# L0 cross-attention: averages in column tiles, scores in quarter tiles, key turns inside the steps; scan inputs as whole-array products

## The chip, the cores and the metric

The kernel runs on one core of one Trainium2 chip, as a single launch. The metric is the device time of that launch in microseconds, the median over runs. All tensors are 32-bit floats except a mask of bytes.

## What is computed

The reference is a network of four layers. Each has a cross-attention to a context, a second block (attention or a state-space scan) and a feed-forward block. B = 8 batches of S = 64 tokens (512 tokens), model width D = 256, context of 1601 tokens a batch. Two kinds of block matter here. The first is the cross-attention of layer L0:

```python
xn, ln = layernorm(x, ln_x_g, ln_x_b), layernorm(latents, ln_l_g, ln_l_b)
q = (ln @ Wq)                                    # 16 heads of 64
kv = concatenate([xn @ Wkv, ln @ Wkv], axis=1)   # 1601 + 64 = 1665 keys
qn, kn = rmsnorm(q, qn_g) * scale, rmsnorm(k, kn_g)   # over the 64 of a head
sim = where(padded_mask, einsum('bhid,bhjd->bhij', qn, kn), max_neg)
out = einsum('bhij,bhjd->bhid', softmax(sim), v)
return out @ Wout + bout
```

The second is the scan inside the L1 and L2 blocks that the kernel calls `mamba` (L1 twice, forwards and backwards with 512 channels; L2 once with 256):

```python
h = exp(dt * A) * h + dt * u * B      # over time, 16 states a channel
y = (h * C).sum(states) + u * D
```

## The kernel before, in words

Every engine has its own instruction list, written out by hand in order of issue. Semaphores carry the order between engines: TensorE (`@block.tensor`), VectorE (`vector`), ScalarE (`scalar`), GpSimd (`gpsimd`) and the DMA issuer SyncE (`sync`). Nothing plans or reorders the work; the order in a block's loop is the order on the engine.

**L0 cross-attention, `l0_xattn`, lines 748 to 1377.** 64 steps: 8 batches times 8 pairs of heads (`STEPS`, `NQ`). A step's keys are a tile of 128 features (two heads of 64) by 1665 keys, in two halves of 833 and 832 (`SPAN`). The values are never formed for all keys: the probabilities weigh the context itself (`mix`), and the value weights are applied to the small result (`apply_v`). The loop is software-pipelined: while step s is scored, keys for s + 1 are made and step s - 1 is weighed. For one step:

- `keys` (L1256) makes one half of the key features in two of the four banks `wide`. VectorE copies it out (`key_copy`, L961), ScalarE squares it (`key_square`, L1148), TensorE averages the squares with a 128x128 block matrix (`means`, L1263), which leaves each average on all 64 rows of its head. VectorE clamps (`key_clamp`, L966), ScalarE takes logarithm and exponential (`key_rnorm`, L1153, L1155), GpSimd multiplies the keys (`keys_normed`, L1084).
- `scores` (L1276) multiplies the keys with a query tile `qd` that holds zeros for the other head, so that the 128 output rows are 2 heads by 64 queries. VectorE adds the mask and takes the maximum (`score_max`, L976, L979), ScalarE takes the exponential of all 1665 columns with their sum (L1161).
- `turn_weights` (L1290) turns the probabilities in 14 tiles; ScalarE and VectorE copy them out (L1167, L986, L991). `mix` (L1304) multiplies each tile with its context tile, 14 products into one bank.
- `divide` (L1001), `turn_mixed` (L1311), `mixed_turned` (L1172), `apply_v` (L1320) and `keep_result` (L1006) finish the step.

At a new batch the context must be turned into features (`turn_keys`, L1240). That uses all four banks of `wide`, so no keys are made in the last step of a batch, and the pipeline starts again after it. The context of the next batch is normalised by VectorE in steps 1 to 4 of the batch (`ctx_stats`, `ctx_norm`, L886 to L901), then multiplied and shifted by GpSimd (`gains`, L1069, L1071).

**Scans, `mamba`.** A piece is one state for two tiles of 128 channels, 1024 columns. `state_input` (L2430) makes dt u B by multiplying the turned dt u with a diagonal matrix of B, VectorE scans (L2224), GpSimd multiplies with C (L2332), and `add_state` (L2450) sums into y. TensorE issues the input of piece p + 2 and then the addition of piece p. L1 has 64 pieces and L2 has 16. Both sorts of product use part of the array: the input tiles have 64 rows, the additions 64 rows and 64 columns. Position (row group, column group) follows from where the operands lie:

```python
last = nc.tensor.matmul(banks[:, i + r, c:c + S],
                        duT[d][r * S:(r + 1) * S, t, m * P:(m + 1) * P],
                        diag[r * S:(r + 1) * S, g % DIAG_RING, t, :], start=True, stop=True)
```

In the profile a matmul of 32-bit floats is recorded as two passes, so counts of L1256, L1304, L2430 and others are twice the number of matmuls; a turn (`transpose`) is one record. `R*C NxM` is the tile of the array (rows and columns) and the moving operand.

## Time and profile before

| | |
|---|---|
| runs | 3814.98, 3816.3, 3809.93 us; median 3814.98 |
| the profiled execution, own time | 3807.82 us |
| its span, first to last instruction | 3806.1 us |
| TensorE busy | 3305.7 us (87%) |
| VectorE, ScalarE, GpSimd busy | 1744.9 (46%), 1256.9 (33%), 706.9 us (19%) |
| mean granted clock of TensorE | 0.916 of 2.4 GHz |
| L0 cross-attention | about 20 to 1394 us |
| L1 scan, L2 scan | 2210 to 2400 us, 2986 to 3073 us |

The span is what the trace covers; the launch itself adds 1.7 us. The granted clock has two levels, 1.00 (2.4 GHz) and 0.50 (1.2 GHz). A matmul's recorded duration includes its run through the array, so consecutive matmuls overlap: time is read from the start of one group to the start of the next. The last 0.16 us of a row of matmuls at 1.00 is this tail.

### The profile page before, as it was taken

Reading aid. Unit: us, or ns where it says so; the run is one execution under the profiler, and the core shown is the slowest. Engines: PE = TensorE matmul, PEld = TensorE weight load, DVE = VectorE, ACT = ScalarE, POOL = GpSimd, SP = SyncE. Lnnn points to the kernel's source line nnn. Section 1 sums busy time; section 2 is a strip of 40 time slices with the busy share of each in tenths; the row PEclk is TensorE's granted clock in tenths of the full one; section 3 lists DMA queues with packets and bytes.
Section 4 is the critical chain, followed back from the end, with each engine's and each line's share of the span. In section 5 each row is a group of like instructions: output and inputs, shape, how many; then the busy total and the mean of one; then the engine's idle time right before and its main releaser. Section 6 shows DMA issues by size and latency. Waiting matters only on the chain. (4 is left out here: it accounts for less than half of the span.)

```text
span 3806.1 us, 43637 instructions
## 1 busy us (share of the span) xinstructions
PE 3305.7 (87%) x17548; PEld 2145.0 (56%) x17548; DVE 1744.9 (46%) x3610; ACT 1256.9 (33%) x1940; POOL 706.9 (19%) x338
## 2 busy tenths in 40 slices
PE   6999999999999986788888689899875889978865
PEld 3666666666666654445455366554443556667644
DVE  5545545455454434355455567434421420055544
ACT  3444444444444411144444365222211412111111
POOL 3423234232332200000000057200000210024300
PEclk9999999999999997899899899899987679989977
DMA  3000000000000001300100011111145121133100
GB/s 119 1 21 1 21 1 21 21 1 21 1 21 1 1 4 46 113 20 18 35 18 1 4 40 46 70 70 69 55 135 186 38 85 73 44 132 104 52 11 28
DMA packets 63495, 166.34 MB, mean 44 GB/s; under 512 B 3512, under 2 KB 44624, under 8 KB 60368
## 3 DMA queue, kind: packets, MB, share of 16 engines
q1 hardware_dynamic: 63312, 163.80, 12.4%
q8 instruction: 128, 2.10, 0.2%
q14 instruction: 55, 0.45, 0.0%
HBM read 162.64 MB, written 0.62 MB: 43 GB/s over the span
## 5 line engine op out<-in xcount | busy, mean ns | idle before, releaser
L1304 PE MATMUL L_xattn_bank<-L_xattn_keys_tok,L_xattn_probsT 128*128 128x256 f32 (+2 forms) x1792 | 409.8, 383 | 0.6 <-DVE L_xattn_probsT L991 0.6
L1084 POOL TENSOR_TENSOR L_xattn_k_normed<-L_xattn_k_normed,L_xattn_k_square 128x833 f32<-128x833 f32 (+1 forms) x128 | 248.6, 1961 | 871.0 <-ACT L_xattn_k_square L1155 871.0
L1256 PE MATMUL L_xattn_wide<-L_xattn_keys_feat,weights_a 128*128 128x512 f32 (+2 forms) x1024 | 383.0, 518 | 1.3 <-DVE L_xattn_keys_feat L956 1.3
L1304 PEld LDWEIGHTS L_xattn_bank<-L_xattn_keys_tok,L_xattn_probsT 128*128 128x128 f32 (+2 forms) x1792 | 334.8, 190 | 72.1 <-issue 21.2
L1256 PEld LDWEIGHTS L_xattn_wide<-L_xattn_keys_feat,weights_a 128*128 128x128 f32 x1024 | 185.1, 189 | 166.0 <-issue 140.7
L2815 PE MATMUL L_ffn_bank<-L_ffn_expert_w,L_ffn_hidden 128*128 128x256 f32 x928 | 227.0, 408 | 48.7 <-DVE L_ffn_hidden L2679 36.3
L961 DVE COPY L_xattn_k_normed<-L_xattn_wide 128x833 f32<-128x833 f32 (+1 forms) x128 | 131.3, 1026 | 259.6 <-PE L_xattn_wide L1256 259.6
L2815 PEld LDWEIGHTS L_ffn_bank<-L_ffn_expert_w,L_ffn_hidden 128*128 128x128 f32 x928 | 188.4, 205 | 98.0 <-DVE L_ffn_hidden L2679 38.7
L2224 DVE TENSOR_TENSOR_SCAN L_attn_state<-L_attn_decay,L_attn_banks 128x1024 f32<-128x1024 f32 x80 | 182.8, 2286 | 104.4 <-PE L_attn_banks L2430 104.4
L2430 PEld LDWEIGHTS L_attn_banks<-L_attn_B_diagonal,L_attn_dt_u_tok 64*128 64x128 f32 x2560 | 175.2, 216 | 77.5 <-issue 75.1
L1263 PE MATMUL L_xattn_wide<-L_xattn_k_square,const 128*128 128x512 f32 (+2 forms) x512 | 206.6, 526 | 6.3 <-ACT L_xattn_k_square L1148 6.3
L2332 POOL TENSOR_TENSOR L_attn_state<-L_attn_state,L_attn_C_rows 128x1024 f32<-128x1024 f32 x80 | 188.3, 2354 | 105.6 <-DVE L_attn_state L2224 105.5
L1510 DVE CUSTOM_DVE_ANT_0 L_xattn_scores<-L_xattn_banks,L_xattn_mask 128x512 f32<-128x512 f32 (+1 forms) x256 | 131.4, 570 | 162.2 <-issue 162.2
L1566 ACT ACTIVATE L_xattn_probsT<-L_xattn_banks 128x512 f32<-128x512 f32 (+1 forms) x208 | 122.6, 596 | 246.1 <-PE L_xattn_banks L1643 246.1
L2689 DVE SCALAR_TENSOR_TENSOR x_tok<-L_ffn_bank,L_ffn_combine_e,x_tok 128x256 f32<-128x256 f32 x100 | 41.5, 478 | 353.9 <-PE L_ffn_bank L2815 353.9
L2795 PE MATMUL L_ffn_wide<-z_feat,L_ffn_expert_w 128*128 128x512 f32 x432 | 192.1, 598 | 1.0 <-DVE L_ffn_combineT L2657 1.0
L1276 PE MATMUL L_xattn_wide<-L_xattn_k_normed,L_xattn_q_by_head 128*128 128x512 f32 (+2 forms) x512 | 189.8, 512 | 0.0
L2430 PE MATMUL L_attn_banks<-L_attn_B_diagonal,L_attn_dt_u_tok 64*128 64x64 f32 x2560 | 186.7, 304 | 3.5 <-ACT L_attn_B_diagonal L2286 3.5
L1148 ACT ACTIVATE L_xattn_k_square<-L_xattn_k_normed 128x833 f32<-128x833 f32 (+1 forms) x128 | 115.3, 901 | 220.9 <-DVE L_xattn_k_normed L961 220.9
L1643 PE MATMUL L_xattn_banks<-const,L_xattn_scores 128*128 128x128 f32 (+1 forms) x832 | 140.5, 297 | 45.8 <-DVE L_xattn_scores L1518 42.2
L966 DVE TENSOR_SCALAR L_xattn_k_square<-L_xattn_wide 128x833 f32<-128x833 f32 (+1 forms) x128 | 131.4, 1026 | 92.6 <-PE L_xattn_wide L1263 92.6
L976 DVE CUSTOM_DVE_ANT_0 L_xattn_scores<-L_xattn_wide,L_xattn_mask_row 128x833 f32<-128x833 f32 (+1 forms) x128 | 130.8, 1022 | 59.5 <-issue 59.5
(429 smaller groups left out, 5227.2 us busy)
## 6 DMA issues: line engine op xcount, KB each, us to landing
L_xattn_ctx_feat<-in_ctx_feat SPq DMA_DIRECT2D x24, 1601.0 KB, 10.0
L_ffn_expert_w<-in_x_L_ffn SPq DMA_DIRECT2D x9, 2568.0 KB, 9.0
L_ffn_expert_w<-in_x_L_ffn SPq DMA_DIRECT2D x8, 2052.0 KB, 8.5
L_xattn_keys_tok<-in_ctx_tok SPq DMA_DIRECT2D x8, 1536.0 KB
...
```

What stands on the lines that cost most here:

```text
L966: nc.vector.tensor_scalar(sq[:, a:a + n], ps, 1e-16, None, ALU.max).then_inc(k_clamped, 1)
L1084: nc.gpsimd.tensor_tensor(kn[:, s % 2, a:a + n], kn[:, s % 2, a:a + n], sq[:, a:a + n], ALU.mult).then_inc(kn_ready, 1)
L1256: last = nc.tensor.matmul(wide[:, 2 * h + c, 0:n], wk[:, k, p * P:(p + 1) * P], xnT[:, k, a:a + n], start=(k == 0), stop=(k == KT - 1))
L1263: last = nc.tensor.matmul(wide[:, 2 * h + c, 0:n], blk, sq[:, a:a + n], start=True, stop=True)
L1276: last = nc.tensor.matmul(wide[:, 2 * h + c, 0:n], qd[:, p, :, :].rearrange("p a s -> p (a s)"), kn[:, s % 2, a:a + n], start=True, stop=True)
L1304: last = nc.tensor.matmul(bS[:, 0:D], pT[0:r, t, :], xn[b % 2][0:r, t, :], start=(t == 0), stop=(t == TILES - 1))
L1643: last = nc.tensor.transpose(ps[0:r, 6 + t % 2, j * P:(j + 1) * P], sc[:, j, t * P:t * P + r], L.ident)
L2224: nc.vector.tensor_tensor_scan(h[:, p % RING, :, :, :, :].rearrange("p r j t s -> p (r j t s)"), dA[:, p % RING, :, :, :, :].rearrange("p ...
L2332: nc.gpsimd.tensor_tensor(state, state, C[:, g % C_RING, :, :].unsqueeze(2) .broadcast_to([P, 2, 2, NT * S]), ALU.mult).then_inc(hC_ready, 1)
L2430: last = nc.tensor.matmul(banks[:, i + r, c:c + S], duT[d][r * S:(r + 1) * S, t, m * P:(m + 1) * P], diag[r * S:(r + 1) * S, g % DIAG_RING ...
L2795: last = nc.tensor.matmul(slots[pair % 3][a], w1[:, k, c:c + P], L.zT[:, k, :], start=(k == 0), stop=(k == KT - 1))
L2815: last = nc.tensor.matmul(yps[:, t, :], hs[:, k, t * P:(t + 1) * P], w2[:, k, :], start=(k == 0), stop=(k == n_k - 1))
```

## The change

In the L0 cross-attention:

- The averages of the squares of a quarter of the keys each (417 columns, keys padded to 1668) go into one bank, as four column tiles with a 128x32 matrix `C_MEAN`. Clamp, logarithm and exponential then work on one tile `rk` of 417 columns. `spread` brings the factors back to 128 rows and four banks by four row tiles with `C_SPREAD`. The multiplication of the keys moves from GpSimd to VectorE.
- Scores come from the two heads' rows and two halves of the keys as four 64x64 tiles; `qd` goes. The output rows are now (key half, query), the banks (head, column). Each key half gets its own maximum. `swap_halves`, `compare_halves` and `weigh_halves` join the two softmax halves.
- The context lies in 14 tiles of 119 rows (54 + 64 in the last). `mix` is 28 matmuls in 64-wide column tiles; the sum over the key halves is in `turn_mixed`, a product with `L.fold`.
- `turn_keys` uses the two banks of the weight turns, a group at a time, in steps 5 and 6 of the batch before; the feature tiles are double. `ctx_norm` of the first half moves from step 3 to step 2, of the second from 4 to 3.

In `mamba`: the input uses 128x128 tiles with the whole diagonal, the state lies in time order instead of by halves of the batch pairs, and the store of the C rows is one DMA instead of two.

```diff
+    c[:, C_MEAN:C_MEAN + 32] = (r[:, None] // 64 == np.arange(32)[None, :] % 2) / 64.0
+    c[:, C_SPREAD:C_SPREAD + P] = r[:, None] % 32 == r[None, :] // 64
+    c[r, C_SWAP + (r + 64) % P] = 1
...
+                def key_clamp(s):
+                    dve.wait_ge(k_meaned, s + 1)
+                    nc.vector.tensor_scalar(rk[:, :], wide[:, 0, 0:QK], 1e-16, None, ALU.max).then_inc(k_clamped, 1)
+
+                def keys_normed(s):
+                    dve.wait_ge(k_spread, s + 1)
+                    for x in range(2):
+                        k = kn[:, s % 2, 2 * x * QK:2 * (x + 1) * QK].rearrange("p (a n) -> p a n", n=QK)
+                        nc.vector.tensor_tensor(k, wide[:, 2 * x:2 * x + 2, 0:QK], k, ALU.mult).then_inc(kn_ready, 1)
...
+                def compare_halves(s):
+                    dve.wait_ge(swapped, s + 1)
+                    chain(nc.vector.tensor_tensor(over[:, :], ns[:, 0:2], bO[:, 320:322], ALU.subtract))
+                    nc.vector.tensor_scalar(over[:, :], over[:, :], 80.0, None, ALU.min).then_inc(over_ready, 1)
+
+                def weigh_halves(s):
+                    dve.wait_ge(over_exp, s + 1)
+                    chain(nc.vector.tensor_tensor(wt[:, :], over[:, :], bO[:, 322:324], ALU.mult))
+                    chain(nc.vector.tensor_tensor(wt[:, :], wt[:, :], ns[:, 2:4], ALU.add))
+                    nc.vector.reciprocal(rs[:, :], wt[:, :]).then_inc(sum_inverted, 1)
...
                                 ctx_stats(b + 1, 1)
+                                ctx_norm(b + 1, 0)
                             if p == 3:
-                                ctx_norm(b + 1, 0)
-                            if p == 4:
                                 ctx_norm(b + 1, 1)
...
+                def means(s):
+                    pe.wait_ge(k_squared, 2 * s + 2)
+                    for j in range(4):
+                        last = nc.tensor.matmul(wide[32 * j:32 * (j + 1), 0, 0:QK], L.const[:, C_MEAN:C_MEAN + 32],
+                                                sq[:, j * QK:(j + 1) * QK], start=True, stop=True)
                     last.then_inc(k_meaned, 1)
-                def scores(s, h):
+                def spread(s):
+                    pe.wait_ge(k_rnorm, 2 * s + 2)
+                    for j in range(4):
+                        last = nc.tensor.matmul(wide[:, j, 0:QK], L.const[32 * j:32 * (j + 1), C_SPREAD:C_SPREAD + P],
+                                                rk[32 * j:32 * (j + 1), :], start=True, stop=True)
+                    last.then_inc(k_spread, 1)
+
+                def scores(s):
+                    pe.wait_ge(kn_ready, 2 * min(s + 1, STEPS - 1) + 2)
+                    if s + 1 == STEPS:
+                        pe.wait_ge(s_taken, 2 * s)
+                    for e, n in ((0, 512), (1, HALF - 512)):
+                        for h in range(2):
+                            head = slice(h * DH, (h + 1) * DH)
+                            for c in range(2):
+                                k0 = c * HALF + 512 * e
+                                last = nc.tensor.matmul(wide[c * S:(c + 1) * S, 2 * h + e, 0:n],
+                                                        qT[head, p, b * S:(b + 1) * S], kn[head, s % 2, k0:k0 + n],
+                                                        start=True, stop=True)
                     last.then_inc(scored, 1)
...
+                def swap_halves(s):
+                    pe.wait_ge(exp_ready, 2 * s + 2)
+                    if s >= 2:
+                        pe.wait_ge(att_ready, s - 1)
+                    nc.tensor.matmul(bO[:, 320:324], L.const[:, C_SWAP:C_SWAP + P], ns[:, :], start=True, stop=True
+                                     ).then_inc(swapped, 1)
+
+                def mix(s, h, tiles):
                     b = s // NQ
+                    if tiles[0] == 0:
+                        pe.wait_ge(pT_even, 2 * s + h + 1)
+                        pe.wait_ge(pT_odd, 2 * s + h + 1)
+                        if s >= 1:
+                            pe.wait_ge(oh_ready, s)
+                    for t in tiles:
+                        for c in range(2):
+                            r = key_rows(t + HALF_T * c)
+                            last = nc.tensor.matmul(bS[c * S:(c + 1) * S, h * D:(h + 1) * D],
+                                                    pT[0:r, h, t, c * S:(c + 1) * S], xn[b % 2][0:r, t + HALF_T * c, :],
+                                                    start=(t == 0), stop=(t == HALF_T - 1))
+                    if h == 1 and tiles[-1] == HALF_T - 1:
+                        last.then_inc(mixed, 1)
                 def turn_mixed(s):
                     pe.wait_ge(oh_ready, s + 1)
+                    pe.wait_ge(sum_inverted, min(s + 2, STEPS))
+                    for h in range(2):
+                        for k in range(KT):
+                            c = (h * KT + k) * S
+                            last = nc.tensor.matmul(bO[:, c:c + S], oh[:, h, k * P:(k + 1) * P], L.fold,
+                                                    start=True, stop=True)
                     last.then_inc(oh_turned, 1)
...
+                        keys(s + 1, 1)
+                    if behind:
+                        swap_halves(s - 1)
+                        turn_weights(s - 1, 0)
+                        turn_weights(s - 1, 1)
+                        turn_weights(s - 1, 2)
+                    if ahead:
+                        means(s + 1)
+                    if behind:
+                        mix(s - 1, 0, range(HALF_T))
+                        turn_weights(s - 1, 3)
+                    if ahead:
+                        spread(s + 1)
                     if s >= 2:
                         turn_mixed(s - 2)
                     if turns:
+                        pe.wait_ge(pT_even, 2 * s)
+                        turn_keys(b + 1, p - 5, 0)
+                        pe.wait_ge(pT_odd, 2 * s)
+                        turn_keys(b + 1, p - 5, 1)
                     if s >= 2:
                         apply_v(s - 2)
+                    if behind:
+                        mix(s - 1, 1, range(3))
                     if s < STEPS:
+                        scores(s)
+                    if behind:
+                        mix(s - 1, 1, range(3, HALF_T))
                     if turns:
+                        turn_keys(b + 1, p - 5, 2)
+                        turn_keys(b + 1, p - 5, 3)
...
-                            for r in range(2):
-                                c = (j * NT + t) * S
-                                last = nc.tensor.matmul(banks[:, i + r, c:c + S],
-                                                        duT[d][r * S:(r + 1) * S, t, m * P:(m + 1) * P],
-                                                        diag[r * S:(r + 1) * S, g % DIAG_RING, t, :],
-                                                        start=True, stop=True)
+                            last = nc.tensor.matmul(banks[:, i + j, t * P:(t + 1) * P],
+                                                    duT[d][:, t, m * P:(m + 1) * P],
+                                                    diag[:, g % DIAG_RING, t, :], start=True, stop=True)
                     last.then_inc(input_made, 1)
...
-                            y = banks[j * S:(j + 1) * S, 2 * (p % PC) + r, :]
-                            last = nc.tensor.matmul(y.rearrange("p (t r s) -> p r t s", r=2, s=S),
-                                                    L.fold[r * S:(r + 1) * S, :],
-                                                    h[r * S:(r + 1) * S, p % RING, :, j, :, :],
+                            last = nc.tensor.matmul(banks[j * S:(j + 1) * S, 2 * (p % PC) + r, :],
+                                                    L.fold[r * S:(r + 1) * S, :], h[r * S:(r + 1) * S, p % RING, j, :],
                                                     start=False, stop=True, skip_group_check=True)
                     last.then_inc(y_added, 1)
```

The order of TensorE in a step before, from the averages on (names: `wide` four banks, `bank` a single one):

```order
L1263 MATMUL L_xattn_wide<-L_xattn_k_square,const 128x512
L1263 MATMUL L_xattn_wide<-L_xattn_k_square,const 128x321
L1320 MATMUL L_xattn_bank<-L_xattn_mixed_tokensT,weights_a 64x64 x4
L1263 MATMUL L_xattn_wide<-L_xattn_k_square,const 128x512
L1263 MATMUL L_xattn_wide<-L_xattn_k_square,const 128x320
L1290 MATMUL L_xattn_bank<-const,L_xattn_scores 128x128 x4
L1290 MATMUL L_xattn_bank<-const,L_xattn_scores 65x128
L1290 MATMUL L_xattn_bank<-const,L_xattn_scores 64x128
...
L1304 MATMUL L_xattn_bank<-L_xattn_keys_tok,L_xattn_probsT 128x256 x14
L1256 MATMUL L_xattn_wide<-L_xattn_keys_feat,weights_a 128x512 x2
L1256 MATMUL L_xattn_wide<-L_xattn_keys_feat,weights_a 128x321 x2
L1311 MATMUL L_xattn_bank<-const,L_xattn_mixed_tokens 128x128 x2
```

The same engine in an ordinary step of the change, after the keys:

```order
L1325 MATMUL L_xattn_bank<-L_xattn_neg_max_and_sum,const 128x4
L1317 MATMUL L_xattn_bank<-const,L_xattn_scores 119x128 x11
L1279 MATMUL L_xattn_wide<-L_xattn_k_square,const 32x417 x4
L1338 MATMUL L_xattn_bank<-L_xattn_keys_tok,L_xattn_probsT 64x256 x14
L1317 MATMUL L_xattn_bank<-const,L_xattn_scores 119x128 x3
L1286 MATMUL L_xattn_wide<-L_xattn_k_rnorm,const 128x417 x4
L1350 MATMUL L_xattn_bank<-const,L_xattn_mixed_tokens 128x64 x4
L1360 MATMUL L_xattn_bank<-L_xattn_mixed_tokensT,weights_a 64x64 x4
L1338 MATMUL L_xattn_bank<-L_xattn_keys_tok,L_xattn_probsT 64x256 x6
L1300 MATMUL L_xattn_wide<-L_xattn_k_normed,L_xattn_qT 64x512 x4
L1300 MATMUL L_xattn_wide<-L_xattn_k_normed,L_xattn_qT 64x321 x4
L1338 MATMUL L_xattn_bank<-L_xattn_keys_tok,L_xattn_probsT 64x256 x8
```

Turned result (L1350) and value product (L1360) had half of the keys and the weight turns between them and stand side by side now; the context products are in three pieces.

VectorE in the third step of a batch (step 2) of the change, from the scores' second maximum to the next step's first key copy (`ISA` is the masked maximum):

```order
L993 ISA L_xattn_scores,L_xattn_max<-L_xattn_wide,L_xattn_mask_row 128x833
L993 ISA L_xattn_max 128x1
L996 TENSOR_SCALAR L_xattn_neg_max_and_sum<-L_xattn_max 128x1
L905 BN_STATS L_xattn_ctx_stats<-L_xattn_keys_tok 119x6 x6
L905 BN_STATS L_xattn_ctx_stats<-L_xattn_keys_tok 54x6
L83 MEMSET unused 128x1
L910 BN_AGGR L_xattn_ctx_mean_var<-L_xattn_ctx_stats 119x2 x6
L910 BN_AGGR L_xattn_ctx_mean_var<-L_xattn_ctx_stats 54x2
L913 TENSOR_SCALAR L_xattn_ctx_rstd<-L_xattn_ctx_mean_var 128x7
L920 TENSOR_SCALAR L_xattn_keys_tok<-L_xattn_keys_tok,L_xattn_ctx_mean_var,L_xattn_ctx_rstd 119x256 x7
L1020 TENSOR_TENSOR L_xattn_mixed_tokens<-L_xattn_bank,L_xattn_half_factor 128x512
L973 COPY L_xattn_k_normed<-L_xattn_wide 128x833
```

Before, statistics (L886) and normalisation (L901) of these tiles stood in different steps.

## Rows read from the trace of the kernel before

**Rows 1.** Stretches: length, busy time of PE, PEld, DVE, ACT, POOL, clock, DMA share.

```profile
70.00:1354.00 1284.00, 1277.54 (x5434) 838.75 (x5434) 651.19 (x1420) 552.28 (x751) 393.86 (x177) 1.00 0.03 10
2212.50:2400.00 187.50, 187.41 (x2526) 130.50 (x2520) 145.33 (x65) 111.67 (x245) 146.06 (x62) 0.99 0.14 42
2986.00:3072.00 86.00, 85.69 (x632) 60.56 (x636) 35.56 (x16) 35.41 (x93) 35.19 (x15) 0.50 0.13 41
```

**Rows 2.** Order of time, TensorE, one L0 step: start, duration, line, tile, moving operand, count.

```profile
1165.21 6.40 PE L1304 MATMUL L_xattn_bank<-L_xattn_keys_tok,L_xattn_probsT 128*128 128x256 f32 x28
1171.55 3.06 PE L1256 MATMUL L_xattn_wide<-L_xattn_keys_feat,weights_a 128*128 128x512 f32 x8
...
1177.46 1.04 PE L1290 MATMUL L_xattn_bank<-const,L_xattn_scores 128*128 128x128 f32 x8
1178.34 1.56 PE L1263 MATMUL L_xattn_wide<-L_xattn_k_square,const 128*128 128x512 f32 x4
1179.83 0.46 PE L1320 MATMUL L_xattn_bank<-L_xattn_mixed_tokensT,weights_a 128*64 128x64 f32 x8
...
1182.38 2.96 PE L1276 MATMUL L_xattn_wide<-L_xattn_k_normed,L_xattn_q_by_head 128*128 128x512 f32 x8
1185.18 6.40 PE L1304 MATMUL L_xattn_bank<-L_xattn_keys_tok,L_xattn_probsT 128*128 128x256 f32 x28
```

**Rows 3.** Order of time, TensorE, two steps later, across a change of batch.

```profile
1228.73 6.40 PE L1304 MATMUL L_xattn_bank<-L_xattn_keys_tok,L_xattn_probsT 128*128 128x256 f32 x28
```

**Rows 4.** Order of time, TensorE, a scan piece in L1 and one in L2.

```profile
2283.90 1.09 PE L2450 MATMUL L_attn_banks<-L_attn_state,const 64*64 64x512 f32 x8
2284.92 2.00 PE L2430 MATMUL L_attn_banks<-L_attn_B_diagonal,L_attn_dt_u_tok 64*128 64x64 f32 x32
2286.85 0.66 PE L2450 MATMUL L_attn_banks<-L_attn_state,const 64*64 64x512 f32 x4
...
3020.93 1.98 PE L2450 MATMUL L_attn_banks<-L_attn_state,const 64*64 64x512 f32 x8
3022.85 3.68 PE L2430 MATMUL L_attn_banks<-L_attn_B_diagonal,L_attn_dt_u_tok 64*128 64x64 f32 x32
3026.45 1.13 PE L2450 MATMUL L_attn_banks<-L_attn_state,const 64*64 64x512 f32 x4
```

**Rows 5.** Order of time, TensorE: 64-wide column tiles (L2), short whole-array products (L3).

```profile
2861.48 5.83 PE L717 MATMUL L_xattn_banks<-L_xattn_ctx_tok,L_xattn_probsT 128*64 128x256 f32 x52
...
3479.63 1.05 PE L1981 MATMUL L_xattn_banks<-weights_b,L_xattn_ctx_by_k 128*128 128x128 f32 x8
```

**Rows 6.** Order of time, TensorE, L1 cross-attention, where the tile's shape changes.

```profile
1720.69 0.43 PE L1657 MATMUL L_xattn_banks<-L_xattn_probsT,L_xattn_V 128*32 128x128 f32 x8
1721.05 1.14 PE L1629 MATMUL L_xattn_banks<-L_xattn_kT,L_xattn_q_of_head 32*128 32x512 f32 x8
1722.12 0.55 PE L1643 MATMUL L_xattn_banks<-const,L_xattn_scores 128*128 128x128 f32 x3
```

**Rows 7.** Groups by line: count, busy us, mean ns, idle before, releaser.

```profile
L961 DVE COPY L_xattn_k_normed<-L_xattn_wide 128x833 f32<-128x833 f32 (+1 forms) x128 | 131.3, 1026 | 259.6 <-PE L_xattn_wide L1256 259.6
L1148 ACT ACTIVATE L_xattn_k_square<-L_xattn_k_normed 128x833 f32<-128x833 f32 (+1 forms) x128 | 115.3, 901 | 220.9 <-DVE L_xattn_k_normed L961 220.9
L1172 ACT ACTIVATE L_xattn_mixed_tokensT<-L_xattn_bank 128x256 f32<-128x256 f32 x64 | 24.8, 387 | 263.9 <-PE L_xattn_bank L1311 262.5
```

**Rows 8.** Order of time, VectorE: statistics and normalisation of the next batch's context.

```profile
1106.78 2.05 DVE L886 BATCH_NORM_STATS2 L_xattn_ctx_stats<-L_xattn_keys_tok 128x6 f32<-128x256 f32 x6
...
1126.75 4.07 DVE L901 TENSOR_SCALAR L_xattn_keys_tok<-L_xattn_keys_tok,L_xattn_ctx_mean_var,L_xattn_ctx_rstd 128x256 f32<-128x256 f32 x7
...
1148.76 1.69 DVE L901 TENSOR_SCALAR L_xattn_keys_tok<-L_xattn_keys_tok,L_xattn_ctx_mean_var,L_xattn_ctx_rstd 128x256 f32<-128x256 f32 x5
```

**Rows 9.** Stretches of L2803 alone (128x512, whole array): PE, PEld, clock, DMA.

```profile
3104.00:3107.00 3.00, 3.00 (x5) 1.20 (x4) 0.50 0.00 0
3110.00:3114.00 4.00, 4.00 (x11) 1.82 (x10) 1.00 0.00 0
```

460 lines of the change are left out of this document (202 added, 258 removed).

## The prediction

> **What bounds the kernel now.** I read the stretches first [rows 1]: in the L0 cross-attention, a third of the run, TensorE is busy for 1277.5 of 1284 us at clock 1.00. No other engine comes near that, so only TensorE's queue counts there. Its order of time over one step [rows 2] repeats every 19.97 us (1165.21 to 1185.18): context by weights 6.34, the two key halves with the turned result between them 5.91 (5.6 + 0.3), eight weight turns 0.88, first half of the averages 1.49, then value product, second half and six turns 2.55, scores 2.80. At a new batch the same line starts 43.55 us after 1185.18 instead of 39.94 [rows 2, 3], so a batch change costs 3.61 us, seven times.
>
> The scans differ between layers. In L1 the clock stands at 0.99, in L2 at 0.50 for 86 us, with TensorE busy throughout in both [rows 1]. Input plus addition take 1.02 + 1.93 = 2.95 us in L1, and 1.92 + 3.60 = 5.52 in L2 [rows 4]: the L2 scan runs at the 1.2 GHz level from its first piece to its last.
>
> **Prices.** Whole-array products: 1665 columns in 2.80 us, 1.68 ns a column; a turn of 128 columns 0.11 [rows 2]. Passes that each load 128 columns of weights come every 0.11 us, eight in 1.05 less the last one's tail of 0.16 [rows 5]. Tiles side by side do run together: 13 pairs of 64-wide column tiles took 5.83 us less a tail of 0.16, 0.436 a pair of 256 columns [rows 5]. But changing shape is visible [rows 6]: four column tiles of 128 columns take 0.36 instead of 0.215, four row tiles of 512 columns 1.07 instead of 0.86. That is 0.145 and 0.21; I take 0.15 a change, since most of the new ones are between column tiles and the whole array. The Trainium skill speaks against this change here: TensorEngine Tiling, under Key Properties, says that switching the tiling mode drains TensorE. It gives no time, and the rows agree.
>
> **The new L0 step.** TensorE's work: keys 5.6 as before; swap of maxima, two passes, 0.2; fourteen turns 1.53; averages in four column tiles, 417 columns, 0.70 (before about 3.0); spreading them back in four row tiles 0.70 (new); context by weights 14 pairs at 0.436 = 6.1 (6.34); turned result, eight passes at 0.11 since it is now a product with the fold, 0.9 (0.3); value product 0.25; scores in four quarter tiles, 833 columns, 1.4 (2.80). Sum 17.4. The shape changes about ten times a step instead of twice; two changes fall into waits, eight cost 1.2.
>
> Two waits appear. (1) The averages now need both squares, and only the swap and eleven turns (1.4 us) stand between the second key half and them. Against that: 0.2 to the copy, copy 1.03, 0.1, square 0.90, 0.05 [rows 7] = 2.28. So TensorE idles 0.9. Before, copy and square of one half ran beside products of the other. (2) The value product follows directly behind the turn it needs: 0.2, ScalarE's copy 0.39 [rows 7], 0.07 = 0.66. A whole key half covered this before.
>
> The step is 17.4 + 1.2 + 0.9 + 0.66 = 20.1 us, 0.13 longer, over 61 steps **+8 us**. The clamp, logarithm and exponential of 417 columns (each near half of the 0.9 to 1.03 of rows 7) and the normalisation, moved from GpSimd to VectorE as two of about 1.03, hide behind 3.2 us and 2.2 us of context products. If that cover went, each would cost its own length.
>
> **Batch changes.** The 28 key turns (3.05 us) move into two steps, fill wait (2) there, and add about 1.85 instead of 3.61. But VectorE's queue gets tighter. From the end of the scores it needs 2.8 us for both maxima and 0.68 for the division. The second key copy is due after 7.9 us and the first takes 1.03 before it, so 3.4 us are free; before, it had the whole 6.34 us of context products and more. In the third step of a batch the context's statistics (seven at 0.33, aggregates and waits, 3.3 us) and its normalisation (seven at 0.32 when undisturbed, the row says 4.07 for seven behind a GpSimd product) [rows 8] now follow each other: 5.6 to 7.4 us, so 2.2 to 4.0 late. I take 2.7 since GpSimd is idle then, 0.3 for the step before, 1.3 for small VectorE operations held up by GpSimd's gains and mask, and 1.4 for one fall of the clock in the gap. A batch costs 7.5 instead of 3.6: **+27 us**. The start loses the overlap of halves: one pass through averages, clamp, logarithm, exponential, spread and normalisation (+6). The end has a longer chain of maxima, swap and turns (+3). L0 in sum: +44; its bounds are the cases below, -1 and +82.
>
> **Scans.** Sixteen half-height matmuls in pairs of 64 columns become eight whole-array ones of 128 columns. At the high clock the pairs took 1.93 us [rows 4], sixteen passes of 0.11 plus changes; the new ones are sixteen passes of 0.11 [rows 5] plus the same changes. L1 gains nothing, 0 within 0.1 x 64 = 6 us. ScalarE's wider diagonals have 5.9 us per two pieces there and need under 5. In L2 the clock decides. The small tiles began it at the low level and, without a pause, never brought the clock back [rows 1]. Whole-array products did elsewhere: at the start of the L2 mixture of experts the same line fills both stretches [rows 9], and the clock is 0.50 in the first and 1.00 three us later. With the array filled I expect 2.95 a piece after one or two pieces: 84.3 us (2986.3 to 3070.6) become 84.3 x 2.95/5.52 = 45.1 plus 2 for the cold start. **-37 us**; if it stays low, -1. VectorE and GpSimd keep up with 2.95 in L1, with the same two instructions a piece.
>
> Sum: +44 - 37 = **+7 us** on the profiled execution's 3807.8, so 3815. The runs' median lies 7.2 above that execution: **3822**. What can be told from no change is about 0.2%, 7.6 us.
>
> **The other ways.**
> *Faster: the shape changes are cheap.* The changes of rows 6 may be an effect of waiting for data there, and weights may be loaded ahead. At 0.05 a change the step is 19.36: 61 x -0.61 = -37, plus 36 for batches and ends, minus 37: **3777**. For it: tiles already run as pairs without loss. Against: rows 2 show 2.55 for value product, averages and turns where columns and turns account for 1.40 + 0.25 + 0.65 = 2.30, so two changes cost 0.25. The Trainium skill's TensorEngine Tiling, Theoretical Speedup, promises up to 4x for tiles in four and would put L0 on this side or lower. Chance 0.28.
>
> *Slower: VectorE's queue sets the step.* It carries both key copies, clamp, normalisation and maxima, about 10 us, in a chain of hand-overs. It decides once anything holds the second key copy: each 0.1 us later is 0.1 us on every step, since wait (1) has no cover left. With 0.3 more a step (+18) and 9.5 instead of 7.5 a batch (+14), and 6 for the ends: **3860**. For: wait (1) exists on every step. Against: the hand-overs are already counted at their measured size. Chance 0.18.
>
> *The L2 clock stays low* (or falls in L0's waits for the same sum): +36, **3858**. Against: rows 9. Chance 0.06. *Tiles do not run together in the new shapes*: averages, scores and context would double or worse, over 4100 us; rows 5 and 6 exclude nearly all of it. Chance 0.01.
>
> My forecast has 0.47, with its own range 3799 to 3845, about 0.12 of it over 0.2% faster, 0.17 within, 0.18 slower. Together: faster 0.40, same 0.17, slower 0.43. The range 3770 to 3866 takes in both neighbours.
>
> **What would show it.** Steps of 20.1 us; a gap of about 0.4 to 0.5 before the third group of weight turns and before the averages; 0.66 idle before the value product; a step 2 to 3 us longer third in each batch; no long step at a batch's end; L1 scan at 2.95 a piece; L2 scan at clock near 1.00. I am wrong if the step is under 19.6 or over 20.5, or if the L2 scan keeps 5.5 us a piece.

## The result, and the profile after

The changed kernel takes 3853.53 us (median of 4 runs, 3848.35 to 3857.23) against 3812.45 for the one before in the same session. The ratio is 1.0108, 95% interval 1.0093 to 1.0123: **slower by 41 us**. That is inside the range (3770 to 3866), 31 us above the number, and on the side given 0.43. It is outside the forecast's own range (3799 to 3845): the wider range holds it only because it takes in the rivals. The traces differ by 49 us and the medians by 41, since the profiled execution of the changed kernel (3857.2) was the longest of its four, and that of the kernel before (3807.8) lies below its median.

| part, from the traces | before | after | difference |
|---|---|---|---|
| span of the profiled execution | 3806.1 | 3855.4 | +49.3 |
| L0 cross-attention, to its output projection | 1379.8 | 1459.0 | +79.1 (forecast +44) |
| from there to the L1 scan's first input | 829.8 | 834.4 | +4.6 (0) |
| L1 scan, first input to last | 190.8 | 193.9 | +3.1 (0) |
| L2 scan, first input to last | 84.0 | 47.2 | -36.8 (-37) |

An ordinary L0 step in order of time (TensorE: start, duration, line, tile, moving operand, count, idle before):

```profile
1375.61 3.24 PE L1338 MATMUL L_xattn_bank<-L_xattn_keys_tok,L_xattn_probsT 119*64 119x256 f32 x28
1378.78 0.59 PE L1317 MATMUL L_xattn_bank<-const,L_xattn_scores 128*119 128x128 f32 x3
1379.30 0.98 PE L1286 MATMUL L_xattn_wide<-L_xattn_k_rnorm,const 32*128 32x417 f32 x8
1380.21 1.10 PE L1350 MATMUL L_xattn_bank<-const,L_xattn_mixed_tokens 128*128 128x64 f32 x8
1381.79 0.46 PE L1360 MATMUL L_xattn_bank<-L_xattn_mixed_tokensT,weights_a 128*64 128x64 f32 x8 [0.47 <-ACT L_xattn_mixed_tokensT L1178]
1382.07 1.47 PE L1338 MATMUL L_xattn_bank<-L_xattn_keys_tok,L_xattn_probsT 119*64 119x256 f32 x12
1383.48 1.63 PE L1300 MATMUL L_xattn_wide<-L_xattn_k_normed,L_xattn_qT 64*64 64x512 f32 x16
1385.04 1.95 PE L1338 MATMUL L_xattn_bank<-L_xattn_keys_tok,L_xattn_probsT 119*64 119x256 f32 x16
1386.92 5.86 PE L1272 MATMUL L_xattn_wide<-L_xattn_keys_feat,weights_a 128*128 128x512 f32 x16
1392.61 0.28 PE L1325 MATMUL L_xattn_bank<-L_xattn_neg_max_and_sum,const 128*128 128x4 f32 x2
1392.75 1.00 PE L1317 MATMUL L_xattn_bank<-const,L_xattn_scores 128*119 128x128 f32 x7
1394.20 0.67 PE L1317 MATMUL L_xattn_bank<-const,L_xattn_scores 128*119 128x128 f32 x4 [0.45 <-ACT L_xattn_probsT L1168]
1394.90 0.91 PE L1279 MATMUL L_xattn_wide<-L_xattn_k_square,const 128*32 128x417 f32 x8
```

The answer to [rows 2]: from start to start, context products 3.17 + 1.41 + 1.88 = 6.46, keys 5.69, averages 0.84, spread 0.91, scores 1.56. The next step's products start at 1395.74, so the step is 20.13 us. The waits are where they were forecast: 0.45 ahead of the third weight group, about 0.26 ahead of the averages, and 1.58 from turned result to value product (which is 0.64 longer than the 0.94 that the same place takes in steps with key turns, below).

The same engine across steps 2 to 6 of one batch, the rows that differ:

```profile
485.06 3.25 PE L1338 MATMUL L_xattn_bank<-L_xattn_keys_tok,L_xattn_probsT 119*64 119x256 f32 x28
...
505.44 0.67 PE L1317 MATMUL L_xattn_bank<-const,L_xattn_scores 128*119 128x128 f32 x4 [2.23 <-ACT L_xattn_probsT L1168]
506.13 1.62 PE L1279 MATMUL L_xattn_wide<-L_xattn_k_square,const 128*32 128x417 f32 x8
507.68 4.16 PE L1338 MATMUL L_xattn_bank<-L_xattn_keys_tok,L_xattn_probsT 119*64 119x256 f32 x28
...
530.41 4.74 PE L1338 MATMUL L_xattn_bank<-L_xattn_keys_tok,L_xattn_probsT 119*64 119x256 f32 x28 [1.61 <-issue]
...
552.03 3.25 PE L1338 MATMUL L_xattn_bank<-L_xattn_keys_tok,L_xattn_probsT 119*64 119x256 f32 x28
...
573.01 3.25 PE L1338 MATMUL L_xattn_bank<-L_xattn_keys_tok,L_xattn_probsT 119*64 119x256 f32 x28
...
578.55 0.98 PE L1256 MATMUL L_xattn_bank<-const,L_xattn_keys_tok 119*128 119x119 f32 x8
...
584.59 0.83 PE L1256 MATMUL L_xattn_bank<-const,L_xattn_keys_tok 119*128 119x119 f32 x6
586.84 5.86 PE L1272 MATMUL L_xattn_wide<-L_xattn_keys_feat,weights_a 128*128 128x512 f32 x16 [1.41 <-ACT L_xattn_keys_feat L1144]
```

Four extra costs show. The third weight group waits 2.23 instead of 0.45. The averages and context products around 507 and 531 take 1.55, 4.09 and 4.66 instead of 0.84 and 3.17: the clock falls to its low level for part of them. The context product waits 1.61 for something that the row can't name. At the batch's end the first key product waits 1.41 for ScalarE's copy of a turned feature tile. Averaged over six batches (the second to the seventh), steps 0 to 7 last 20.13, 20.13, 22.31, 22.74, 21.18, 20.98, 22.65, 20.13. That is 9.2 us a batch over eight ordinary steps; with the first batch, which has a step 1 of 19.02 and no fall of the clock, it is 8.7.

VectorE and GpSimd around the unnamed wait:

```profile
526.92 2.92 DVE L1007 TENSOR_SCALAR L_xattn_max_difference<-L_xattn_max_difference 128x2 f32<-128x2 f32 x1
529.76 0.55 DVE L1001 COPY L_xattn_probsT<-L_xattn_bank 119x384 f32<-119x384 f32 x1
```

```profile
522.86 3.44 POOL L1087 TENSOR_TENSOR L_xattn_keys_tok<-L_xattn_keys_tok,weights_a 119x1536 f32<-119x1536 f32 x1 [12.39 <-DVE L_xattn_keys_tok L920]
526.38 3.44 POOL L1089 TENSOR_TENSOR L_xattn_keys_tok<-L_xattn_keys_tok,weights_a 119x1536 f32<-119x1536 f32 x1
```

The clamp of two numbers (L1007), 0.17 us elsewhere, lasts until GpSimd's product ends at 529.8, and the weight copy that TensorE needs stands behind it.

The start of L0: stretches (length, PE, PEld, DVE, ACT, POOL, clock, DMA share, GB/s), then VectorE's first statistics.

```profile
18.00:26.00 8.00, 4.32 (x11) 2.74 (x12) 3.72 (x12) 0.60 (x1) 0.00 (x0) 1.00 0.63 208
26.00:35.00 9.00, 3.64 (x6) 1.17 (x4) 0.00 (x0) 0.00 (x0) 0.00 (x0) 0.82 0.52 138
```

```profile
35.31 2.39 DVE L905 BATCH_NORM_STATS2 L_xattn_ctx_stats<-L_xattn_keys_tok 119x6 f32<-119x256 f32 x7 [11.71 <-DMA L_xattn_keys_tok<-in_ctx_tok]
```

VectorE waits 11.7 us for the context's load, at 138 to 208 GB/s. The same in the kernel before:

```profile
18.00:26.00 8.00, 4.71 (x12) 2.76 (x13) 3.51 (x8) 0.60 (x1) 0.00 (x0) 1.00 1.03 338
...
25.99 2.38 DVE L886 BATCH_NORM_STATS2 L_xattn_ctx_stats<-L_xattn_keys_tok 128x6 f32<-128x256 f32 x7 [2.79 <-DMA L_xattn_keys_tok<-in_ctx_tok]
```

The end of L0 differs too. In its last steps no keys are left to be made, and TensorE stands still for the exponentials; the first of two such places:

```profile
1428.97 0.38 PE L1325 MATMUL L_xattn_bank<-L_xattn_neg_max_and_sum,const 128*128 128x4 f32 x2 [1.72 <-ACT L_xattn_scores L1162]
...
1431.29 4.85 PE L1338 MATMUL L_xattn_bank<-L_xattn_keys_tok,L_xattn_probsT 119*64 119x256 f32 x28
```

The longest wait in the same part of the kernel before is 0.68. From the first context product behind the last keys to the output projection it is 43.1 us (from 1415.87) against 31.3.

The scans, in L1 and then in L2, answer to [rows 4]:

```profile
2309.71 2.05 PE L2465 MATMUL L_attn_banks<-L_attn_B_diagonal,L_attn_dt_u_tok 128*128 128x128 f32 x16
2311.69 1.09 PE L2483 MATMUL L_attn_banks<-L_attn_state,const 64*64 64x512 f32 x8
2312.71 2.05 PE L2465 MATMUL L_attn_banks<-L_attn_B_diagonal,L_attn_dt_u_tok 128*128 128x128 f32 x16
...
3073.30 3.50 PE L2465 MATMUL L_attn_banks<-L_attn_B_diagonal,L_attn_dt_u_tok 128*128 128x128 f32 x16 [1.94 <-ACT L_attn_B_diagonal L2325]
3076.73 1.09 PE L2476 MATMUL L_attn_banks<-L_attn_u,L_attn_D_diagonal 64*64 64x512 f32 x8
3077.75 3.84 PE L2465 MATMUL L_attn_banks<-L_attn_B_diagonal,L_attn_dt_u_tok 128*128 128x128 f32 x32
```

L1 pieces take 3.00 us (before 2.95). In L2 only the first input is slow (3.43); from 3076.73 on all runs at the high level and later pieces take 3.00.

### The profile page after: what moved, and what is told of

It reads as the page before. It is cut to its first block and busy times, and to the rows that moved or that the text cites. A ratio compares the mean times of both kernels' runs of the same rounds, so it can differ in the third digit from the quotient of the medians.

```text
span 3855.4 us, 48058 instructions
## 1 busy us (share of the span) xinstructions
PE 3248.2 (84%) x19612; PEld 1997.4 (52%) x19612; DVE 1817.3 (47%) x3935; ACT 1147.2 (30%) x2004; POOL 469.1 (12%) x218
## 5 line engine op out<-in xcount | busy, mean ns | idle before, releaser
L1338 PE MATMUL L_xattn_bank<-L_xattn_keys_tok,L_xattn_probsT 119*64 119x256 f32 (+1 forms) x3584 | 440.1, 392 | 11.3 <-issue 11.3
L1338 PEld LDWEIGHTS L_xattn_bank<-L_xattn_keys_tok,L_xattn_probsT 119*64 119x64 f32 (+1 forms) x3584 | 252.3, 140 | 192.3 <-issue 58.0
L1162 ACT ACTIVATE L_xattn_scores<-L_xattn_scores,L_xattn_neg_max_and_sum 128x833 f32<-128x833 f32 x128 | 126.8, 991 | 308.3 <-DVE L_xattn_neg_max_and_sum L996 308.2
L993 DVE CUSTOM_DVE_ANT_0 L_xattn_scores<-L_xattn_wide,L_xattn_mask_row 128x833 f32<-128x833 f32 x128 | 130.8, 1022 | 145.2 <-issue 145.2
L2827 PE MATMUL L_ffn_wide<-z_feat,L_ffn_expert_w 128*128 128x512 f32 x432 | 192.3, 598 | 1.0 <-DVE L_ffn_combineT L2689 1.0
L1087 POOL TENSOR_TENSOR L_xattn_keys_tok<-L_xattn_keys_tok,weights_a 119x1792 f32<-119x1792 f32 (+2 forms) x24 | 65.2, 2718 | 1036.6 <-DVE L_xattn_keys_tok L920 1036.6
L2465 PEld LDWEIGHTS L_attn_banks<-L_attn_B_diagonal,L_attn_dt_u_tok 128*128 128x128 f32 x1280 | 150.6, 193 | 66.5 <-issue 64.9
L1686 PE MATMUL L_xattn_banks<-const,L_xattn_scores 128*128 128x128 f32 (+1 forms) x832 | 141.1, 298 | 45.7 <-DVE L_xattn_scores L1561 42.2
L1317 PE MATMUL L_xattn_bank<-const,L_xattn_scores 128*119 128x128 f32 x896 | 144.7, 290 | 41.3 <-ACT L_xattn_probsT L1168 41.3
L2465 PE MATMUL L_attn_banks<-L_attn_B_diagonal,L_attn_dt_u_tok 128*128 128x128 f32 x1280 | 165.5, 283 | 3.9 <-ACT L_attn_B_diagonal L2325 3.9
L1686 PEld LDWEIGHTS L_xattn_banks<-const,L_xattn_scores 128*128 128x128 f32 (+1 forms) x832 | 92.6, 147 | 114.2 <-DVE L_xattn_scores L1561 47.0
```

The costliest lines, as they stand in the source:

```text
L993: nc.vector.tensor_tensor_reduce(sc2[:, h, :], ps, mrow[b % 2][:, :], 1.0, -3.0e38, ALU.add, ALU.max, mx[:, h:h + 1]).then_inc(s_taken, 1)
L1317: last = nc.tensor.transpose(bT[0:TR, g % 2, (t - a) * P:(t - a + 1) * P], sc2[:, h, t * TR:(t + 1) * TR], L.ident)
L1338: last = nc.tensor.matmul(bS[c * S:(c + 1) * S, h * D:(h + 1) * D], pT[0:r, h, t, c * S:(c + 1) * S], xn[b % 2][0:r, t + HALF_T * c, :], s ...
L1686: last = nc.tensor.transpose(ps[0:r, 6 + t % 2, j * P:(j + 1) * P], sc[:, j, t * P:t * P + r], L.ident)
L2465: last = nc.tensor.matmul(banks[:, i + j, t * P:(t + 1) * P], duT[d][:, t, m * P:(m + 1) * P], diag[:, g % DIAG_RING, t, :], start=True, s ...
L2827: last = nc.tensor.matmul(slots[pair % 3][a], w1[:, k, c:c + P], L.zT[:, k, :], start=(k == 0), stop=(k == KT - 1))
```

## The experiments

All 11 kernels ran in three sessions beside the one before, four or five runs each. Ratios are to it; the changed kernel's is 1.0108. Its own runs and those of its variants spread more than those of the kernel before, one of them (value product later) from 3816.95 to 3840.42, so small effects are read from steps of the trace.

| kernel | median us | ratio, 95% interval |
|---|---|---|
| scan_only | 3773.41 | 0.9908, 0.9893 to 0.9924 |
| xattn_only | 3892.69 | 1.0215, 1.0201 to 1.0229 |
| l2_scan_only | 3773.89 | 0.9905, 0.9890 to 0.9920 |
| scan_burst | 3777.65 | 0.9916, 0.9903 to 0.9930 |
| load_split | 3850.98 | 1.0112, 1.0097 to 1.0127 |
| apply_later | 3829.66 | 1.0063, 1.0049 to 1.0076 |
| norm_later | 3827.37 | 1.0052, 1.0039 to 1.0066 |
| turn_early | 3845.03 | 1.0099, 1.0083 to 1.0114 |
| diff_in_psum | 3839.29 | 1.0082, 1.0068 to 1.0096 |
| five_edits | 3781.14 | 0.9924, 0.9911 to 0.9938 |
| filled_start | 3771.39 | 0.9904, 0.9889 to 0.9919 |

### The two halves of the change apart

**scan_only**: the kernel before with the whole new `mamba`.

> The kernel before with only the new scans (whole-array inputs, state in time order). The change as a whole cost +49 us in the profiled executions, and the trace splits it into L0 +79, the L1 cross-attention +3, the L1 scan +3, the L2 scan -36. If the parts add up, this kernel is 33 us under the one before, about 3779 us, with 3.00 us a piece in L1 instead of 2.95 and the L2 scan at clock 1.00 from its third piece. Rival: the L2 clock rose because L0's new times moved everything after it against the clock's own beat; then the L2 scan keeps 5.5 us a piece here and the kernel is 3 us slower than before.

Ratio 0.9908, 35 us faster; the L2 scan lasts 47.2 us as in the changed kernel. The L2 clock does not hang on L0's times.

**xattn_only**: the changed kernel with the whole old `mamba`.

> The changed kernel with the scans of before: the L0 cross-attention's change alone. If the parts add, the whole change (ratio 1.0108, +41) less the scans' (ratio 0.9908, -35) leaves +76, ratio 1.020, 3884; the L2 scan is back at 5.5 us a piece and clock 0.50. If L0's later times alone raise the L2 clock, it is +40, as the whole.

Ratio 1.0215, 82 us slower (6 more than expected), the L2 scan back at 84.0 us and clock 0.50. The parts add within the intervals: +2.15% - 0.92% = +1.23% against 1.08% (0.93 to 1.23).

**l2_scan_only**: both versions of `mamba` in one kernel, the old called for L1, the new for L2.

> The kernel before with the new scan in L2 alone and the old one in L1. The new input piece costs 3.00 us against 2.95 at the high clock, 64 times in L1. If that is the products' own cost, this kernel is 3.2 us under the one with both new scans (3773): 3770. If it is noise of the clock, 3773.

No gain: 0.9905 against 0.9908. Its L1 scan lasts 190.8 us from first input to last, against 192.3 in scan_only and 193.9 in the changed kernel. The 0.05 us a piece is real in the rows (in scan_only half of it is hidden, since the clock was high for its first piece, 3.83 us instead of 5.45), but its sum is too small to be found in the time.

### What raised the clock in the L2 scan

**scan_burst**, on the kernel before:

```diff
                 state_input(0)
-                for q in range(PC):
-                    start_y(0, q)
+                for _ in range(1 if ND > 1 else 3):
+                    for q in range(PC):
+                        start_y(0, q)
```

> The kernel before with its old half-height inputs; only the 8 start matmuls of 64x512 of the L2 scan (L2442) are issued three times with the same result. It asks what raised the L2 clock. Theory one: the whole-array inputs did it by filling the array; then the old tiles stay at 0.50 here and the kernel is about 7 us slower (16 matmuls at 0.43) than before. Theory two: any dense row of long matmuls at the scan's start raises it, as the 16 such matmuls do in L1, and the old inputs hold it; then the L2 pieces take 2.95 us and the kernel is 3812 - 37 + 5 = about 3780.

The edit repeats eight passes (four products) twice more. Their row in the kernel before, and what follows it:

```profile
2989.92 1.98 PE L2442 MATMUL L_attn_banks<-L_attn_u,L_attn_D_diagonal 64*64 64x512 f32 x8
2991.84 7.09 PE L2430 MATMUL L_attn_banks<-L_attn_B_diagonal,L_attn_dt_u_tok 64*128 64x64 f32 x64
```

The order of time on TensorE in this kernel:

```profile
2990.23 3.68 PE L2430 MATMUL L_attn_banks<-L_attn_B_diagonal,L_attn_dt_u_tok 64*128 64x64 f32 x32 [1.73 <-ACT L_attn_B_diagonal L2286]
2993.84 4.29 PE L2442 MATMUL L_attn_banks<-L_attn_u,L_attn_D_diagonal 64*64 64x512 f32 x24
2998.06 3.79 PE L2430 MATMUL L_attn_banks<-L_attn_B_diagonal,L_attn_dt_u_tok 64*128 64x64 f32 x64
3001.78 1.09 PE L2450 MATMUL L_attn_banks<-L_attn_state,const 64*64 64x512 f32 x8
3002.80 2.00 PE L2430 MATMUL L_attn_banks<-L_attn_B_diagonal,L_attn_dt_u_tok 64*128 64x64 f32 x32
```

Theory two. With sixteen more 64x512 passes, on quarter tiles, the clock comes up during their own row. Then the old half-height inputs take 1.93 us a piece and hold it for the whole scan (49.9 us from first input to last, 0.9916). In the changed kernel it comes up at the first row of whole-array inputs, 3.43 us long; but whole-array inputs are needed neither to raise the clock nor to keep it.

### The start

**load_split**, on the changed kernel (with the wait raised from 32 to 48):

```diff
-                    sp.dma_start(xn[b % 2][0:TR, 0:TILES - 1, :], rows[0:near, :].rearrange("(t p) d -> p t d", p=TR)
-                                 ).then_inc(ctx_loaded[b % 2], 16)
+                    tiles = rows[0:near, :].rearrange("(t p) d -> p t d", p=TR)
+                    sp.dma_start(xn[b % 2][0:112, 0:TILES - 1, :], tiles[0:112]).then_inc(ctx_loaded[b % 2], 16)
+                    sp.dma_start(xn[b % 2][112:TR, 0:TILES - 1, :], tiles[112:TR]).then_inc(ctx_loaded[b % 2], 16)
```

> The changed kernel with the context's load split into rows 0 to 111 and 112 to 118 of each 119-row tile. In the changed kernel the first statistics begin at 35.3 us instead of 26.0, and the DMA engines are 0.4 to 0.5 busy from 18 us on, where the 128-row load kept them 0.9 busy. If 119 rows are spread over 7 of the 16 engines (119 = 7 x 17), the 112 rows use all and the start gains about 9 us: 3844. If the load is late for another reason (order on the queue, the larger constants), nothing changes: 3853.

The same views of this kernel:

```profile
18.00:26.00 8.00, 4.29 (x11) 2.75 (x12) 3.72 (x12) 0.60 (x1) 0.00 (x0) 1.00 1.06 305
26.00:35.00 9.00, 3.49 (x6) 1.05 (x4) 5.19 (x23) 0.41 (x2) 0.00 (x0) 0.99 1.05 210
```

```profile
29.73 2.38 DVE L906 BATCH_NORM_STATS2 L_xattn_ctx_stats<-L_xattn_keys_tok 119x6 f32<-119x256 f32 x7 [6.11 <-DMA L_xattn_keys_tok<-in_ctx_tok]
```

The DMA share goes from 0.63 and 0.52 to full, and the statistics begin 5.6 us earlier; the first key turns start at 68.7 instead of 73.3. The order on the queue and the larger constants are as in the changed kernel, so the row count of the tile costs most of the late start, 5.6 of 9.3 us. That gain is less than the 9 expected, and the time as a whole doesn't show it (1.0112 for 3850.98 us, where 3844 was expected): the 4.7 us lie within the intervals. The Trainium skill, DMA: Bandwidth & Descriptors, under "Why a DMA increments its semaphore by 16 and not by 1", says that a transfer is spread over the largest number of engines up to 16 that divides its slowest dimension on both sides, which gives 7 for 119 rows and 16 for 112 or 128. The trace agrees nearly: the shares of 0.63 and 0.52 lie above 7/16 = 0.44, and from 21 to 27 us it has 7 to 11 packets under way at a time, against 16 to 22 in load_split.

### The ordinary step

**apply_later**, on the changed kernel:

```diff
-                    if s >= 2:
-                        apply_v(s - 2)
                     if behind:
                         mix(s - 1, 1, range(3))
+                    if s >= 2:
+                        apply_v(s - 2)
```

> The changed kernel with the value product (L1360) issued behind the first three tiles of the second context product instead of ahead of them. If the 0.66 us ahead of it is a wait for ScalarE's copy of the turned result, the three tiles (1.40) cover it, and an ordinary step takes 19.5 instead of 20.13, in about 48 steps (the 14 with turned keys had it filled already): -30 us, 3823. Rival: VectorE's queue sets the step; then the time appears again as a longer gap ahead of the third weight group and the step stays near 20.1.

The value product in an ordinary step of this kernel, without a wait:

```profile
1350.34 1.10 PE L1350 MATMUL L_xattn_bank<-const,L_xattn_mixed_tokens 128*128 128x64 f32 x8
1351.37 1.52 PE L1338 MATMUL L_xattn_bank<-L_xattn_keys_tok,L_xattn_probsT 119*64 119x256 f32 x12
1352.72 0.45 PE L1360 MATMUL L_xattn_bank<-L_xattn_mixed_tokensT,weights_a 128*64 128x64 f32 x8
```

The ordinary step is 19.63: 0.50 shorter, since the 0.64 of waiting goes and the same three rows are 0.14 longer in their new order. The third weight group still waits 0.45. From first context product to output projection it is 1300.2 us against 1332.0. The median falls by 0.45% of the time, some 17 us, less than the 32 of the profiled execution, which was the fastest of its five. The wait was real, and VectorE's queue doesn't set the ordinary step.

### The batch

**norm_later**, on the changed kernel:

```diff
-                                ctx_norm(b + 1, 0)
                             if p == 3:
+                                ctx_norm(b + 1, 0)
+                            if p == 4:
                                 ctx_norm(b + 1, 1)
```

> The changed kernel with both normalisations of the next context one step later, as before (steps 3 and 4 of a batch instead of 2 and 3). In the changed kernel the third weight group of step 2 starts 1.78 us late, behind a key copy that stands behind the normalisation on VectorE. If VectorE's queue is the cause, that step falls from about 22 to 20.13 plus what the clock costs. What remains by the theory that GpSimd's gains hold up VectorE's small operations: the gains then run one step later too, and the steps after each normalisation still carry about 1.7 us. Sum between -1.8 and +0 a batch: 3840 to 3853. If the clock's falls come from that gap, up to another 1.5 a batch.

More than expected: 1.0052, some 21 us under the changed kernel. Steps 2 and 3 are both at 20.13 in every batch, step 4 at 21.8, and one stretch at low clock is left between first context product and end of L0 instead of ten. In step 4 the held clamp is back (2.92 us, GpSimd's second product beside it) and the context product waits 1.60. The L0 loop is some 27 us shorter in the trace. Seven waits of 1.78 are 12.5 of it; the rest goes with the clock, which falls once instead of ten times. The gap of 1.60 is still there in every batch, so a fall can follow such a gap and need not.

**turn_early**, on the changed kernel (the copies move with the turns on both engines):

```diff
                     if behind:
                         mix(s - 1, 1, range(3))
+                    if turns:
+                        turn_keys(b + 1, p - 5, 2)
+                        turn_keys(b + 1, p - 5, 3)
                     if s < STEPS:
                         scores(s)
                     if behind:
                         mix(s - 1, 1, range(3, HALF_T))
-                    if turns:
-                        turn_keys(b + 1, p - 5, 2)
-                        turn_keys(b + 1, p - 5, 3)
```

> The changed kernel with key turns 2 and 3 of steps 5 and 6 ahead of the scores instead of behind the last context product, and their copies ahead of maxima and exponentials. The step at the end of a batch is 22.65 instead of 20.98 + 0, with 1.57 between the last turn and the first key product. If that is ScalarE's copy standing behind two exponentials, it goes: 7 x 1.57 = -11 us, 3842. Rival: the copies then delay the maxima, and with them the next key copies; then the 1.6 us come back ahead of the third weight group.

The last step of the turns goes from 22.65 to 21.17, the one before from 20.98 to 21.17: 1.3 a batch, and no new gap ahead of the third weight group. L0's loop is 7.4 us shorter, the ratio 1.0099. The direction is shown by the steps; the intervals of the two ratios overlap.

**diff_in_psum**, on the changed kernel:

```diff
-                    chain(nc.vector.tensor_tensor(over[:, :], ns[:, 0:2], bO[:, 320:322], ALU.subtract))
-                    nc.vector.tensor_scalar(over[:, :], over[:, :], 80.0, None, ALU.min).then_inc(over_ready, 1)
+                    chain(nc.vector.tensor_tensor(bO[:, 324:326], ns[:, 0:2], bO[:, 320:322], ALU.subtract))
+                    nc.vector.tensor_scalar(over[:, :], bO[:, 324:326], 80.0, None, ALU.min).then_inc(over_ready, 1)
```

> The changed kernel with the difference of the two maxima (L1006) left in the accumulator bank, so that the clamp (L1007) reads it from there and no longer from SBUF. In the changed kernel L1007 takes 0.17 us, but 1.5 and 2.9 beside GpSimd's products of the gains, and holds the weight copy behind it 1.68 us in step 3 of a batch. Theory: a VectorE operation whose operands all lie in SBUF waits for GpSimd's product to end, one that reads the accumulator does not. Then L1007 takes 0.17 everywhere and the kernel gains 7 x 1.7 = 12 us, with the clock's fall behind it up to 20: 3833 to 3842. If the order of semaphores holds it, nothing changes: 3853.

All instructions of L1007 (count, duration min/median/max) in the changed kernel, and in this one:

```profile
L1007 DVE TENSOR_SCALAR L_xattn_max_difference<-L_xattn_max_difference x64: 168/170/2926, 125.1 to 1445.5; 128x2 f32<-128x2 f32 x64
```

```profile
L1007 DVE TENSOR_SCALAR L_xattn_max_difference<-L_xattn_bank x64: 158/159/160, 122.9 to 1426.3; 128x2 f32<-128x2 f32 x64
```

And beside GpSimd's product in this kernel:

```profile
520.52 3.46 POOL L1089 TENSOR_TENSOR L_xattn_keys_tok<-L_xattn_keys_tok,weights_a 119x1536 f32<-119x1536 f32 x1
...
521.08 0.16 DVE L1007 TENSOR_SCALAR L_xattn_max_difference<-L_xattn_bank 128x2 f32<-128x2 f32 x1
```

The theory holds: no instruction of L1007 is over 0.160 us. Step 3 falls from 22.74 to 20.64 and step 4 from 21.18 to 20.13 (the clock fall behind the gap is gone too); step 2 does not get shorter (22.65, before 22.31), so it is VectorE's queue there and not GpSimd. Ratio 1.0082. The Trainium skill, SBUF — State Buffer, under "Who interferes with whom", describes this as a pair of ports that GpSimd and certain VectorE operations hold for a whole instruction. The durations agree (2.92 beside GpSimd's 3.44, then 0.16); no run here shows the ports themselves.

### All together

**five_edits**: the five edits above on the changed kernel.

> Load split, value product behind three tiles, normalisation a step later, key turns ahead of the scores and the difference in the accumulator, all at once on the changed kernel. If the causes are separate they add: 3830 (with the value product alone) less 11 for the turns, 12 for the held clamp, 12 for VectorE's queue, some 9 for clock falls in the gaps and 5 for the load: about 3781. If one lies behind another the kernel stays above 3800.

The median is 3781.14, so none of the five hides another. That the sum was met so closely is in part luck: by the medians the five edits alone gain 50 us and together 70, by the L0 loop in the traces 83 and 69, so they add only roughly. Steps 0 to 4 and 7 are at 19.63, steps 5 and 6 at 21.32. L0 from first context product to projection takes 1263.3 us against 1275.2 before and 1332.0 in the changed kernel. The new L0 loop is thus faster than the old one once its waits are filled; what it loses to it is the start, where the first context product comes at 119.6 instead of 104.7. From 120 to 1355 us the clock is 1.00 throughout. It beats the kernel before (0.9924) but not scan_only: its L0 ends at 1382.9 us against 1379.8 before, so what it gains is the L2 scan's clock.

**filled_start**: five_edits with the old L1 scan, and before or behind averages, factors and scores of the first two passes:

```diff
+                def fill(n):
+                    for _ in range(n):
+                        nc.tensor.matmul(bS[:, :], L.ident, w[:, 0:512], start=True, stop=True)
...
                 means(0)
+                fill(2)
                 spread(0)
+                fill(2)
```

> The five edits together, the old scan in L1, and at the start of L0 rows of idle-time products into a bank that nobody reads (two or three of 512 columns in each wait of the first two passes through averages, factors and scores; left over from the computation, their result is not used). In the five-edits kernel the first context product is at 119.6 us, 15 later than before, and the keys, factors and scores of the first two steps run at the clock's low level for 24 us. If the low clock is what they lose, about 5.5 us come back: 3781 - 5.5 - 3 = about 3773. If the chain of hand-overs is all, the products only lie in its waits and it is 3778, or more where they overrun a wait.

The second step's keys in five_edits, and the same in this kernel:

```profile
108.91 7.71 PE L1274 MATMUL L_xattn_wide<-L_xattn_keys_feat,weights_a 128*128 128x512 f32 x16 [1.31 <-DVE L_xattn_max L994]
...
105.44 5.86 PE L1274 MATMUL L_xattn_wide<-L_xattn_keys_feat,weights_a 128*128 128x512 f32 x16 [1.30 <-DVE L_xattn_max L994]
```

The first context product comes at 114.3 instead of 119.6: from 72 us on the granted clock is 1.00 instead of 0.78, and the 5.3 us were its. Ratio 0.9904, 3771.39 us. With scan_only and l2_scan_only this is the best, and the three can't be told apart.

## Why the prediction came out as it did

- **The number** missed by 31 us, and by 42 in the traces (3857.2 against 3815). L0 has 35 of it: 2 in the steps, 8 in the batch changes, 16 in the start and 9 in the end. The two parts up to the end of the L1 scan have 8, and the L2 scan nothing.
- **The ordinary step** was right: 20.1 forecast (its terms add up to 20.16), 20.13 measured, by errors that nearly cancel. The waits are 0.71 and 0.64 (forecast 0.9 and 0.66). Above columns and turns, averages, spread, scores, context and keys cost 0.14, 0.21, 0.16, 0.36 and 0.09, and the fourteen weight turns 0.43 (1.96 for 1.53; 0.16 of it is the tail in front of a wait). That is 1.4 together for the 1.2 put down to changes of shape. No run varies the changes alone, so that they are the cause is argued. "The shape changes are cheap" fell: at 0.05 a change the step would be 19.36.
- **The L2 scan** was right in size (-36.8 for -37), and half right in its reason. The small tiles did not bring the clock back, and it came up at the first whole-array row. But "with the array filled" was not the condition: sixteen more passes of 512 columns on quarter tiles did it as well (scan_burst). L1 had shown as much: there the clock came back during its own row of 16 such passes (3.30 us long, at 2211.88), and the small tiles behind it held 0.99.
- **Batch changes**: forecast 7.5 each against 3.6 before, measured 8.7 (8 of the 35 us missing). The step that failed is "the key turns add about 1.85, no long step at a batch's end". The turns themselves add 1.7, but ScalarE's queue was not followed there: the last feature copies stand behind two exponentials of 1.1 us, and the next keys wait for them 1.41 (turn_early). VectorE's queue (1.8 for a forecast 2.7) and the held clamp (1.7 for 1.3) were near. The rest, about 2 a batch for 1.4, goes with the clock: it fell nine times in seven batches.
- **Start and end** were the large miss: forecast +9, measured +34. The start is +22.3 (first context product at 126.9 instead of 104.7), where "the start loses the overlap of halves (+6)" counted neither the load nor the clock. The key turns begin 9.1 later behind the load in tiles of 119 rows, of which load_split gets back 4.7. From there to the first context product it is 53.6 us, 51.3 in five_edits, 45.7 in filled_start and 40.5 before. So the longer chain at the high clock is about 5 and was forecast well; the other 8 go with the clock, of which filled_start shows 5.3. The end is +11.8 for a forecast +3. In it are two waits of 1.72 for exponentials and a fall of the clock (4.85 for 3.24); no run takes the end apart.
- **The L1 parts** (+4.6 ahead of the L1 scan, +3.1 in it) were forecast as nothing. The first has no changed code, and it isn't L0's either: scan_only, with the old L0, has 833.2. It goes with the clock, which is at its low level for 195 us there before, 204 in the changed kernel and 205 in scan_only. The second is 0.05 a piece, inside the 6 us bound.
- **The rivals.** The two numbers nearest to the result are 3858 (the L2 clock stays low) and 3860 ("VectorE's queue sets the step"), and neither mechanism holds. The L2 clock rose. Every ordinary step stays at 20.13, apply_later shortens it with VectorE's order unchanged, and the queue costs one step in eight. That the range reaches as far as the result is therefore luck in part: the miss comes from the load, from the clock at the start, from the end and from ScalarE's queue.
